# The tail of an audio tower kernel in a new order, with dummy products in TensorE's waits

## The chip, the cores and the metric

The kernel runs on one core of one Trainium2 chip. The metric is the time of one execution on the device in microseconds (us); the time of a kernel is the median of several runs. One further execution of each kernel is taken with the hardware profiler. Its *span* is the time from its first to its last instruction, and the trace comes from it.

## The reference

The input is 16 sequences of 256 steps and 64 channels. Three layers follow each other:

```python
# 1. tokenizer: depthwise convolution (5 taps, stride 2) -> 128 tokens, norm over a whole sequence, PReLU
h = prelu(batch_norm(conv(x, w) + b) * gamma + beta, alpha)
# 2. attention with L1 distances, 8 heads, on the layer norm of h
n = layernorm(h)
q, vf, vb = split(n @ wqv.T + bqv)               # per head 64 wide
k = n[:, :, None, :] * wk
a = softmax(-sum(|q[s] - k[t]|, axis=-1) / 8)     # over s, with one extra logit of zero
o = sum_heads(einsum('bsdh,bshw->bdhw', a, vf) + einsum('bdsh,bshw->bdhw', a, vb))
h = h + n + (o * sigmoid(1.702 * o)) @ fanin.T + fanin_b
# 3. six experts, the best two per token, on the layer norm of h
n = layernorm(h)
p = softmax(relu(n @ rw1 + rb1) @ rw2 + rb2); top 2 of p, softmax over the two -> weights
h = h + sum_e weight[e] * (relu(relu(n @ w1[e] + b1[e]) @ w2[e] + b2[e]) @ w3[e] + b3[e])
```

## The kernel before

The 16 sequences ("batches") are handled in eight groups `G` of two. Attention is a loop over eight *stages* `S`, one for each group, of 16 *sets* `k` each. In a set, VectorE and ScalarE each compute some of eight *pieces* of max(q - x, 0) (`relu_piece`, 128x1024 elements each) into one of three slots of the tile `D`. `act_pieces(S, k)` gives ScalarE three or four of the eight, VectorE has the rest. TensorE sums a set with 32 small products (`distances`) into four PSUM banks and frees the slot (`set_free`). PSUM has eight banks: a stage's sums lie in four of them, and everything else that happens beside it uses the other four (`side(S, j)`).

Between the sets of stage S the kernel finishes group S-1: ScalarE takes the exponentials (`exps(G, j)`, a pair of heads each), VectorE divides by their sum (`normalise`), TensorE transposes (`transpose_a`), ScalarE copies the result (`save_at`), TensorE multiplies with V (`mix`). Queries and values of group S+1 are projected there too. Each engine runs its own list of instructions in the order written by hand, and semaphores join them: an instruction that waits holds all that stand behind it on its engine.

The norm of the tokenizer is done for batches in the parts `EARLY` (0-1, 2-3, 4-7, 8-11, 12-15). For a part n VectorE runs `affine(n, 0..2)`, `prelu(n, 0..1)`, `norm_stats`, `norm_aggregate`, GpSimd the power (`norm_root`), VectorE `norm_scale`; TensorE then runs `transpose_x(n)` into bank `XT_BANK[n]`, and ScalarE `save_xt(n)`, which makes `neg_x`, the bias of the pieces. `linear_part(G)` starts a stage's sums with the linear part of the distance, 16 small products. In stage 0, part 2 (batches 4 to 7) is normed on VectorE after sets 9 to 12, transposed by TensorE after the stage, and `save_xt(2)` is done by ScalarE after set 0 of stage 1.

Behind the last set stands the *tail*. It first finishes group 7 (exponentials, normalisation, transposes of A, mixes); this stretch is called the transition here. Then a *loop* runs over twelve *units* `u`, each a pair of experts for a quarter of the batches: `first_layer(u)` on TensorE, its relu (`first_relu`, on VectorE for units 0 to 2 and on ScalarE from 3 on), `second_layer(u)`, `second_relu(u)` on ScalarE, `spread_weights(u)` (the routing weights brought onto all partitions, into bank 5), `weigh(u)` on VectorE (relu output times these weights), `third_layer(u)`, which sums the units of a quarter; its first one adds a bias with eight products. `finish(c)` adds the residual and a DMA stores the quarter. The routing itself goes in three parts `LATE` (batches 0-7, 8-11, 12-15): for a part n `project_y`, `add_residual`, the norm, `transpose_x2`, `save_x2t`, `router_first`, `router_hidden`, `router_second`, `router_in`, `router_exp`, `router_probabilities`, `router_ranks`, `router_weights`, `transpose_cw`, `save_cwt`. Part 0 runs inside stages 5 to 7, part 1 from stage 7 into the transition, part 2 behind the last mix, among the units.

In the loop before, the second layer of unit u and the first layer of unit u+3 stand ahead of the third layer of unit u-1:

```python
for u in range(len(UNITS) + 1):
    if u < len(UNITS):
        second_layer(u)
        if 3 <= u + 3 < len(UNITS) and u < 6:
            first_layer(u + 3)
    if u:
        third_layer(u - 1)
    if u < len(UNITS):
        spread_weights(u)
```

`keep_busy(bank, n)` issues n products of two constant 128x128 tiles into a bank that nobody reads then. Before, it is used at the start of the kernel and ahead of stage 0.

Of the kernel before, what the change touches and what calls it, by code (L numbers as in the profile page):

```python
# [13 lines left out]
T = T_IN // 2  # L14
NH = 8
P = 128
# [57 lines left out]
def build(nc, x_t, cols, cols2, rows, out):  # L74
    with ExitStack() as ctx:
# [112 lines left out]
        XT_BANK = (1, 7, 5, 7, 7)  # L188
# [69 lines left out]
        DVE_UNITS = 3  # L258
# [79 lines left out]
        def _(act):  # L338
# [130 lines left out]
            for S in range(NG):  # L469
                for k in range(SETS):  # L470
# [15 lines left out]
                    if S == 1 and k == 0:  # L486
                        save_xt(2)
# [14 lines left out]
                    if S == 7:  # L502
# [18 lines left out]
            save_at(NG - 1, 3)  # L521
            save_cwt(0)
            router_exp(1, 1)
            gate_last(1)
            for u in range(len(UNITS)):
                second_relu(u)
                if DVE_UNITS <= u + 3 < len(UNITS) and u < 6:
                    first_relu(u + 3)
                if u == 0:
                    router_exp(1, 2)  # L530
                if u == 1:
                    last_square(2)
                if u == 3:
                    save_cwt(1)
                    save_x2t(2)
                if u == 4:
                    router_hidden(2)
                if u == 5:
                    router_exp(2, 1)
                if u == 6:  # L540
                    router_exp(2, 2)
                if u == 8:
                    save_cwt(2)
                if 6 <= u < 9:
                    first_relu(u + 3)

        @block.vector
        def _(dve):
# [263 lines left out]
            def weigh(u):  # L812
                dve.wait_ge(h2_ready, 2 * u + 2)
                dve.wait_ge(p_psum, u + 1)
                nc.vector.tensor_tensor(flat(H2c[:, u, :, :]), flat(H2[:, u, :, :]), ps[:, 5, :],  # L815
# [51 lines left out]
            for S in range(NG):  # L867
                for k in range(SETS):
                    pieces(S, k)
                    if S == 0:  # L870
# [26 lines left out]
                        if k == 10:  # L897
                            affine(2, 2)
                            prelu(2, 0)
                        if k == 11:  # L900
                            conv_deviation(2)
                            prelu(2, 1)
                        if k == 12:
                            norm_stats(2)
# [587 lines left out]
```

## Time and profile before

| | |
|---|---|
| median of 3 runs | 663.78 us (663.42 to 664.91) |
| the profiled execution | 666.77 us |
| its span | 665.0 us |
| mean granted TensorE clock in it | 0.969 of 2.4 GHz |
| TensorE, VectorE, ScalarE, GpSimd busy | 644.1, 554.2, 533.8, 20.7 us |
| last set of distances ends | about 598.4 us |
| last mix ends | about 621.7 us |
| last third layer ends | about 662.1 us |

A granted clock of 1.00 is 2.4 GHz and 0.50 is 1.2 GHz. The names of engines in the profile are PE (TensorE, matrix products), PEld (its weight loads), DVE (VectorE), ACT (ScalarE), POOL (GpSimd) and SP (the queue that issues DMAs). Times in a timeline are microseconds from the span's start. A product of float32 operands shows as two instructions.

### The profile page before, as it was taken

How to read it: one execution, taken by the hardware profiler on the slowest of the kernel's cores; microseconds unless marked ns; L12 is line 12 of the kernel's file. 1: busy time of each engine (PE TensorE's matmuls, PEld its weight loads, DVE VectorE, ACT ScalarE, POOL GpSimd, SP SyncE). 2: the span in 40 equal slices, each digit the busy share in tenths (PEclk: the TensorE clock that was granted, in tenths of full speed). 3: DMA queues.
4: the chain of work that ended last, by engine and by line, in shares of the span. 5: the costliest groups of instructions: out<-in, count | busy, mean ns of one | idle time of the engine just before them, and what ended most of it. 6: DMA issues, size and time to landing. Idle time of an engine off the chain costs nothing.

```text
span 665.0 us, 21905 instructions
## 1 busy us (share of the span) xinstructions
PE 644.1 (97%) x9836; PEld 390.4 (59%) x9836; DVE 554.2 (83%) x1072; ACT 533.8 (80%) x793; POOL 20.7 (3%) x24
## 2 busy tenths in 40 slices
PE   8899999999999999999999999999999999995997
PEld 7556556555556655555565555655565556653764
DVE  3677999989998879989998899989979898874552
ACT  1697969997899769986999799978997799845452
POOL 2001020000100000000100000001000000010000
PEclk9699999999999999999999999999999999996896
DMA  6000000000000000000000000000000000000000
GB/s 217 1 2 2 2 2 2 3 2 2 2 2 2 2 2 2 3 2 2 2 2 2 2 3 2 2 2 3 2 3 2 2 2 2 2 2 1 1 18 16
DMA packets 3500, 5.51 MB, mean 8 GB/s; under 512 B 2256, under 2 KB 2768, under 8 KB 3280
## 3 DMA queue, kind: packets, MB, share of 16 engines
q1 hardware_dynamic: 2976, 2.73, 1.3%
q8 instruction: 77, 1.26, 0.8%
q10 hardware_dynamic: 432, 1.40, 0.6%
q14 instruction: 15, 0.12, 0.1%
HBM read 3.60 MB, written 0.52 MB: 6 GB/s over the span
## 4 chain that ended last, share of the span: by engine, by line
PE 87%; DVE 8%; ACT 3%; issue 1%; POOL 1%; DVEq 0%; ACTq 0%; POOLq 0%
PE ps L1098 62%; PE ps L1118 5%; DVE D L335 3%; PE ps L1106 3%; PE ps L1068 3%; PE ps L1076 3%; ACT D L334 2%; PE ps L1221 2%; PE ps L1032 1%; PE ps L1088 1%; PE ps L1172 1%; PE ps L1229 1%; PE ps L1081 1%; PE ps L1184 1%; DVE D L815 1%
## 5 line engine op out<-in xcount | busy, mean ns | idle before, releaser
L1098 PE MATMUL ps<-D,hot 128*32 128x256 f32 x8192 | 463.6, 381 | 2.0 <-DVE D L335 1.2
L1098 PEld LDWEIGHTS ps<-D,hot 128*32 128x32 f32 x8192 | 257.7, 110 | 191.2 <-issue 27.9
L334 ACT ACTIVATE D<-qn,neg_x 128x1024 f32<-128x1024 f32 x211 | 224.2, 1146 | 14.4 <-PE ps L1098 14.0
L334 ACT ACTIVATE D<-xc,neg_x 128x1024 f32<-128x1024 f32 x204 | 217.6, 1156 | 15.4 <-PE ps L1098 14.7
L335 DVE TENSOR_SCALAR D<-xc,neg_x 128x1024 f32<-128x1024 f32 x308 | 208.2, 748 | 1.8 <-PE ps L1098 1.2
L335 DVE TENSOR_SCALAR D<-qn,neg_x 128x1024 f32<-128x1024 f32 x301 | 203.6, 747 | 1.9 <-PE ps L1098 1.4
L389 ACT ACTIVATE A<-ps,neg_xw 128x128 f32<-128x128 f32 x128 | 45.0, 372 | 10.9 <-PE ps L1098 10.9
L718 DVE TENSOR_TENSOR V<-ps,row 128x512 f32<-128x512 f32 x32 | 20.6, 684 | 15.0 <-PE ps L1076 14.9
L1118 PE MATMUL ps<-AT,V 128*64 128x128 f32 x256 | 27.8, 298 | 0.0
L389 ACT ACTIVATION_READ_ACCUMULATOR A<-ps,neg_xw 128x1 f32 x128 | 27.3, 213 | 0.0
L1106 PE MATMUL ps<-const,A 128*128 128x128 f32 x128 | 22.6, 304 | 4.1 <-DVE A L703 4.1
L1118 PE MATMUL ps<-A,V 128*64 128x128 f32 x256 | 26.2, 285 | 0.0
L395 ACT ACTIVATE AT<-ps 128x512 f32<-128x512 f32 x32 | 19.5, 610 | 7.7 <-PE ps L1106 7.6
L1106 PEld LDWEIGHTS ps<-const,A 128*128 128x128 f32 x128 | 14.5, 149 | 17.7 <-issue 11.1
L677 DVE TENSOR_SCALAR xc<-ps,const,inv_wk 128x256 f32<-128x256 f32 x32 | 15.2, 537 | 10.3 <-PE ps L1068 7.3
L703 DVE TENSOR_TENSOR A<-A,rden 128x512 f32<-128x512 f32 x32 | 22.1, 692 | 1.1
L1118 PEld LDWEIGHTS ps<-AT,V 128*64 128x64 f32 x256 | 15.7, 144 | 11.6 <-issue 11.5
L401 ACT ACTIVATE lin_row<-ps 128x256 f32<-128x256 f32 x8 | 3.1, 383 | 23.6 <-PE ps L1081 23.5
L288 POOL TENSOR_TENSOR small<-small,minus_half 128x8 f32<-128x8 f32 (+3 forms) x6 | 10.8, 1802 | 355.8 <-DVE small L647 303.4
L815 DVE TENSOR_TENSOR D<-D,ps 128x512 f32<-128x512 f32 x12 | 8.2, 687 | 16.1 <-PE ps L1197 15.9
L1068 PE MATMUL ps<-XT,const 64*128 64x256 f32 x128 | 20.2, 435 | 0.8 <-ACT XT L352 0.8
L1076 PE MATMUL ps<-const,XT 64*128 64x512 f32 x64 | 18.1, 641 | 0.0
(151 smaller groups left out, 354.3 us busy)
## 6 DMA issues: line engine op xcount, KB each, us to landing
const<-cols SPq DMA_DIRECT2D x1, 1035.0 KB, 10.3
const<-cols ACTq DMA_DIRECT2D x1, 640.0 KB, 6.8
xc<-x_t SPq DMA_DIRECT2D x1, 520.0 KB, 8.6
row<-rows ACTq DMA_DIRECT2D x1, 512.0 KB, 8.2
out<-D SPq DMA_DIRECT2D x4, 128.0 KB, 2.0
xc<-x_t SPq DMA_DIRECT2D x2, 130.0 KB, 6.6
xc<-x_t SPq DMA_DIRECT2D x1, 260.0 KB, 8.1
row<-rows ACTq DMA_DIRECT2D x1, 213.0 KB, 4.9
```

Of the source, the lines that this page charges most:

```text
L334: return nc.scalar.activation(dst, qn[S % 2][:, :, b, :], ACT.Relu, bias=minus_x)
L335: return nc.vector.tensor_scalar(dst, qn[S % 2][:, :, b, :], minus_x, 0.0, ALU.add, ALU.max)
L389: e = nc.scalar.activation(A[:, hd, b, :], R(G)[:, hd, b * T:(b + 1) * T], ACT.Exp, scale=-0.25, bias=neg_xw[:, at, hd:hd + 1], accum_out= ...
L395: nc.scalar.activation(AT[:, 2 * j:2 * j + 2, :, :], ps[:, side(G + 1, j), :].rearrange("p (h b t) -> p h b t", h=2, b=BG), ACT.Copy).then ...
L677: ins = nc.vector.tensor_scalar(qn[G % 2][:, hd, :, :], ps[:, bank + half, k * GC:(k + 1) * GC].rearrange("p (b t) -> p b t", b=BG), cst(" ...
L703: nc.vector.tensor_tensor(A[:, hs, :, :], A[:, hs, :, :], rden[:, hs, :].unsqueeze(3).to_broadcast([P, 2, BG, T]), ALU.mult).then_inc(a_re ...
L718: ins = nc.vector.tensor_tensor(V[:, b, half, :], ps[:, bank[half], :], rw("bv")[:, 512 * half:512 * half + 512], ALU.add)
L1068: ins = nc.tensor.matmul(ps[:, bank + half, k * GC:(k + 1) * GC], wq[rows, 2 * turn + k, :], XT[rows, BG * G:BG * G + BG, :], start=(k == ...
L1076: ins = nc.tensor.matmul(ps[:, bank[half], :], XT[rows, BG * G + b, :], wv[rows, :], start=True, stop=True, skip_group_check=True)
L1098: ins = nc.tensor.matmul(R(S)[32 * g:32 * g + 32, hd, :], hot[:, hd, at:at + 32], D[:, n % SLOTS, g, hd * GC:(hd + 1) * GC], start=False, ...
L1106: ins = nc.tensor.transpose(ps[:, side(G + 1, j), n * T:(n + 1) * T], A[:, 2 * j + n // 2, n % 2, :], ident)
L1118: ins = nc.tensor.matmul(ps[C * b:C * b + C, side(G + 1), 0:T], V[:, b, d, hd * C:(hd + 1) * C], (AT, A)[d][:, hd, b, :], start=(hd == 0 a ...
```

## The change

1. Norm of part 2 (batches 4 to 7): `affine`, `prelu`, statistics and scale leave sets 9 to 12 of stage 0 for sets 0, 1 and 3 of stage 1; `transpose_x(2)` goes behind set 6 of stage 1 into bank 3 instead of bank 5, `save_xt(2)` behind set 8. `linear_part(1)` is issued in one piece. In stage 1 ScalarE takes four pieces only in set 14 and no more in sets 4 and 9.
2. `transpose_x2(1)` and `first_layer(0)` are issued ahead of the last set of the last stage; the first relu of unit 0 is ScalarE's.
3. The transition goes in the order of the exponentials, and before each transpose of A TensorE waits for the exponentials and issues four dummy products (`wait_busy`). `second_layer(0)` and `spread_weights(0)` are moved into it.
4. In the loop the second layer runs two units ahead and the first layer four; the steps of routing part 2 stand earlier (on TensorE `router_first(2)`, `router_second(2)` and `transpose_cw(2)` after units 2, 3 and 6 instead of 4, 5 and 8); four dummies stand ahead of `transpose_x2(2)`. The spreads of units 10 and 11 have banks 0 and 1 for themselves and wait for the last first relu instead of a weighing.

```diff
-        XT_BANK = (1, 7, 5, 7, 7)
+        XT_BANK = (1, 7, 3, 7, 7)
 def act_pieces(S, k):
-            four = k in (1, 2, 4, 5, 7, 8, 10, 11, 13, 14) if S == 0 else k in (4, 9, 14)
+            four = k in (1, 2, 4, 5, 7, 8, 10, 11, 13, 14) if S == 0 else k in ((14,) if S == 1 else (4, 9, 14))
+        P_BANK = {len(UNITS) - 2: 0, len(UNITS) - 1: 1}
+        def spread_psum(u):
+            return ps[:, P_BANK.get(u, 5), :]
 ScalarE
-                    if S == 1 and k == 0:
+                    if S == 1 and k == 8:
                         save_xt(2)
...
+            gate_last(0)
+            first_relu(0)
+            save_x2t(1)
             exps(NG - 1, 0)
+            router_hidden(1)
             exps(NG - 1, 1)
-            save_x2t(1)
-            gate_last(0)
+            save_cwt(0)
             exps(NG - 1, 2)
             exps(NG - 1, 3)
-            save_at(NG - 1, 0)
-            save_at(NG - 1, 1)
-            router_hidden(1)
-            save_at(NG - 1, 2)
-            save_at(NG - 1, 3)
-            save_cwt(0)
             router_exp(1, 1)
+            for j in range(4):
+                save_at(NG - 1, j)
+            router_exp(1, 2)
+            second_relu(0)
             gate_last(1)
+            first_relu(3)
+            second_relu(1)
             for u in range(len(UNITS)):
-                second_relu(u)
-                if DVE_UNITS <= u + 3 < len(UNITS) and u < 6:
-                    first_relu(u + 3)
+                if u + 2 < len(UNITS):
+                    second_relu(u + 2)
+                if u == 0:
+                    last_square(2)
+                if u + 4 < len(UNITS):
+                    first_relu(u + 4)
...
 VectorE
-                        if k == 9:
-                            affine(2, 0)
-                            affine(2, 1)
...
+                    if S == 1:
+                        if k == 0:
+                            affine(2, 0)
+                            affine(2, 1)
+                            affine(2, 2)
+                        if k == 1:
+                            prelu(2, 0)
+                            prelu(2, 1)
+                            norm_stats(2)
+                            norm_aggregate(2)
+                        if k == 3:
+                            norm_scale(2)
...
             second_scale(1)
-            first_relu(0)
+            gated_last(0)
             router_weights(0)
             normalise(NG - 1, 0)
             first_relu(1)
             normalise(NG - 1, 1)
+            router_in(1)
             first_relu(2)
             normalise(NG - 1, 2)
             normalise(NG - 1, 3)
-            gated_last(0)
-            router_in(1)
             router_probabilities(1)
+            router_ranks(1)
+            router_weights(1)
+            weigh(0)
             gated_last(1)
...
+            router_in(2)
             weigh(4)
+            router_probabilities(2)
+            router_ranks(2)
             weigh(5)
-            router_in(2)
-            router_probabilities(2)
+            router_weights(2)
             weigh(6)
             finish(1)
-            router_ranks(2)
             weigh(7)
-            router_weights(2)
 TensorE
+            def wait_busy(j):
+                pe.wait_ge(e_ready, 4 * (NG - 1) + j + 1)
+                keep_busy(side(NG, j), 4)
 def spread_weights(u):
-                if u:
+                if u in P_BANK:
+                    pe.wait_ge(h1_ready, len(UNITS))
+                elif u:
                     pe.wait_ge(h2c_ready, u)
...
-                    if S in (2, 4):
+                    if S in (1, 2, 4):
                         if k == 6:
                             pe.wait_ge(e_ready, 4 * S)
                             transpose_x(S // 2 + 2)
                         if k == 7:
                             pe.wait_ge(neg_x_ready[S // 2 + 2], 2)
-                        if k == 11:
+                        if k == 11 and S > 1:
                             weigh_x(S // 2 + 2)
...
+                        if k == 14:
+                            pe.wait_ge(v_ready, 2 * NG)
+                            transpose_x2(1)
+                            first_layer(0)
                 if S == 0:
                     pe.wait_ge(conv_var[2], 1)
-                    transpose_x(2)
                     pe.wait_ge(row_ready, 2)
                     pe.wait_ge(q_ready, 6)
-                    linear_part(1, (0, 2, 3))
-                    pe.wait_ge(neg_x_ready[2], 2)
-                    linear_part(1, (1,))
+                    linear_part(1)
...
-            pe.wait_ge(v_ready, 2 * NG)
-            transpose_x2(1)
-            first_layer(0)
             transpose_cw(0)
+            first_layer(1)
+            router_first(1)
+            wait_busy(0)
             transpose_a(NG - 1, 0)
-            first_layer(1)
+            router_second(1)
+            wait_busy(1)
             transpose_a(NG - 1, 1)
-            router_first(1)
             first_layer(2)
-            transpose_a(NG - 1, 2)
-            transpose_a(NG - 1, 3)
-            router_second(1)
-            for j in range(4):
-                mix(NG - 1, j)
             pe.wait_ge(cwt_ready[0], 2)
             pe.wait_ge(logit_read[1], 1)
+            second_layer(0)
+            wait_busy(2)
+            transpose_a(NG - 1, 2)
+            wait_busy(3)
+            transpose_a(NG - 1, 3)
+            mix(NG - 1, 0)
+            pe.wait_ge(at_ready, 4 * NG - 2)
             pe.wait_ge(pick_ready, 1)
+            spread_weights(0)
+            for j in range(1, 4):
+                mix(NG - 1, j)
+            first_layer(3)
+            second_layer(1)
+            project_y(2)
             for u in range(len(UNITS) + 1):
-                if u < len(UNITS):
-                    second_layer(u)
-                    if 3 <= u + 3 < len(UNITS) and u < 6:
-                        first_layer(u + 3)
+                if u + 2 < len(UNITS):
+                    second_layer(u + 2)
+                if u + 4 < len(UNITS):
+                    first_layer(u + 4)
                 if u:
                     third_layer(u - 1)
-                if u < len(UNITS):
+                if 0 < u < len(UNITS) - 2:
                     spread_weights(u)
+                if u == len(UNITS) - 3:
+                    spread_weights(u + 1)
+                    spread_weights(u + 2)
                 if u == 0:
-                    project_y(2)
-                if u == 2:
                     pe.wait_ge(h_ready[2], 1)
                     transpose_cw(1)
+                if u == 1:
+                    pe.wait_ge(cwt_ready[1], 2)
+                    keep_busy(4, 4)
+                    transpose_x2(2)
...
```

## Rows read from the trace of the kernel before

**Rows 1.** page of the profile, part 1: engine, busy us, share of the span

```profile
PE 644.1 (97%) x9836; PEld 390.4 (59%) x9836; DVE 554.2 (83%) x1072; ACT 533.8 (80%) x793; POOL 20.7 (3%) x24
```

**Rows 2.** busy time by stretch: us, busy us (instructions) per engine, granted TensorE clock

```profile
598.30:621.70 23.40, 16.19 (x108) 11.67 (x104) 9.22 (x32) 10.12 (x42) 0.00 (x0) 0.64 0.00 1
621.70:654.70 33.00, 30.25 (x350) 21.11 (x348) 17.92 (x59) 17.61 (x42) 1.01 (x1) 1.00 0.06 14
654.70:662.20 7.50, 6.58 (x54) 4.75 (x52) 1.40 (x3) 0.84 (x2) 0.00 (x0) 0.51 0.00 0
```

**Rows 3.** timeline, TensorE, transition: start, us, instruction, [idle before <- releaser]

```profile
591.25 7.11 PE L1098 MATMUL ps<-D,hot 128*32 128x256 f32 x128
...
598.66 0.70 PE L1172 MATMUL ps<-XT,const 64*128 64x256 f32 x4
602.43 0.61 PE L1160 MATMUL ps<-const,cw 128*36 128x128 f32 x4 [3.06 <-DVE cw L804]
...
607.51 1.11 PE L1106 MATMUL ps<-const,A 128*128 128x128 f32 x4 [1.87 <-DVE A L703]
...
621.22 0.39 PE L1118 MATMUL ps<-AT,V 128*64 128x128 f32 x4
621.43 0.39 PE L1118 MATMUL ps<-A,V 128*64 128x128 f32 x4
```

**Rows 4.** timeline, ScalarE, transition: the exponentials

```profile
598.43 0.37 ACT L389 ACTIVATE A<-ps,neg_xw 128x128 f32<-128x128 f32 x1 [9.52 <-PE ps L1098]
...
599.82 0.38 ACT L389 ACTIVATE A<-ps,neg_xw 128x128 f32<-128x128 f32 x1
```

**Rows 5.** timeline, VectorE: five pieces in stage 0, then the tail

```profile
81.14 3.40 DVE L335 TENSOR_SCALAR D<-qn,neg_x 128x1024 f32<-128x1024 f32 x5
...
599.42 0.75 DVE L809 TENSOR_SCALAR D<-ps,const 128x512 f32<-128x512 f32 x1 [5.74 <-PE ps L1172]
...
602.29 0.16 DVE L699 TENSOR_SCALAR den<-den 128x4 f32<-128x4 f32 x1
...
602.70 0.69 DVE L703 TENSOR_TENSOR A<-A,rden 128x512 f32<-128x512 f32 x1
...
643.38 0.30 DVE L780 TENSOR_TENSOR qn<-xn2x 128x144 f32<-128x144 f32 x1
...
645.09 0.18 DVE L785 TENSOR_SCALAR xn2x<-xn2x 128x24 f32<-128x24 f32 x1
...
646.75 0.18 DVE L792 TENSOR_TENSOR xn2x<-xn2x 128x24 f32<-128x24 f32 x1
...
648.67 0.18 DVE L804 TENSOR_TENSOR cw<-xn2x,cw 128x24 f32<-128x24 f32 x1
```

**Rows 6.** timeline, TensorE, from stage 0 into stage 1

```profile
103.74 1.14 PE L1088 MATMUL ps<-lin_row,spread 32*128 32x256 f32 x12
105.16 1.13 PE L1088 MATMUL ps<-lin_row,spread 32*128 32x256 f32 x4 [0.28 <-ACT neg_x L357]
...
121.81 3.66 PE L1098 MATMUL ps<-D,hot 128*32 128x256 f32 x64 [0.82 <-ACT D L334]
```

**Rows 7.** TensorE: a fall of the clock in stage 2, and eight dummy products

```profile
231.70:235.10 3.40, 3.40 (x36) 1.68 (x32) 2.78 (x5) 1.83 (x2) 0.00 (x0) 0.52 0.00 0
...
231.24 5.35 PE L1098 MATMUL ps<-D,hot 128*32 128x256 f32 x64
...
27.13 2.05 PE L1229 MATMUL ps<-ones,mean_w 128*128 128x128 f32 x16
```

**Rows 8.** timeline, TensorE, loop: one unit at full, a third layer at half clock

```profile
627.27 0.66 PE L1184 MATMUL ps<-D,const 64*64 64x256 f32 x8
627.86 0.70 PE L1172 MATMUL ps<-XT,const 64*128 64x256 f32 x4
628.39 1.00 PE L1221 MATMUL ps<-const,D 64*128 64x64 f32 x16
...
656.92 1.97 PE L1221 MATMUL ps<-const,D 64*128 64x64 f32 x16
```

More of the change, by code:

```diff
@@ L510, in _ @@
                             router_exp(0, 2)
+            gate_last(0)
+            first_relu(0)
+            save_x2t(1)
             exps(NG - 1, 0)
+            router_hidden(1)
             exps(NG - 1, 1)
-            save_x2t(1)
-            gate_last(0)
+            save_cwt(0)
             exps(NG - 1, 2)
             exps(NG - 1, 3)
-            save_at(NG - 1, 0)
-            save_at(NG - 1, 1)
-            router_hidden(1)
-            save_at(NG - 1, 2)
-            save_at(NG - 1, 3)
-            save_cwt(0)
             router_exp(1, 1)
+            for j in range(4):
+                save_at(NG - 1, j)
+            router_exp(1, 2)
+            second_relu(0)
             gate_last(1)
+            first_relu(3)
+            second_relu(1)
             for u in range(len(UNITS)):
-                second_relu(u)
-                if DVE_UNITS <= u + 3 < len(UNITS) and u < 6:
-                    first_relu(u + 3)
+                if u + 2 < len(UNITS):
+                    second_relu(u + 2)
                 if u == 0:
-                    router_exp(1, 2)
+                    last_square(2)
+                if u + 4 < len(UNITS):
+                    first_relu(u + 4)
+                if u == 0:
+                    save_cwt(1)
                 if u == 1:
-                    last_square(2)
-                if u == 3:
-                    save_cwt(1)
                     save_x2t(2)
+                if u == 2:
+                    router_hidden(2)
                 if u == 4:
-                    router_hidden(2)
+                    router_exp(2, 1)
                 if u == 5:
-                    router_exp(2, 1)
+                    router_exp(2, 2)
                 if u == 6:
-                    router_exp(2, 2)
-                if u == 8:
                     save_cwt(2)
-                if 6 <= u < 9:
-                    first_relu(u + 3)
         @block.vector
@@ L986, in _ @@
             normalise(NG - 1, 3)
-            gated_last(0)
-            router_in(1)
             router_probabilities(1)
+            router_ranks(1)
+            router_weights(1)
+            weigh(0)
             gated_last(1)
-            router_ranks(1)
-            weigh(0)
             add_residual(2)
@@ L995, in _ @@
             norm_centre(LATE[2], late_centred[2])
+            last_variance(2)
+            second_scale(2)
             weigh(1)
-            router_weights(1)
-            last_variance(2)
             weigh(2)
-            second_scale(2)
             weigh(3)
             finish(0)
+            router_in(2)
             weigh(4)
+            router_probabilities(2)
+            router_ranks(2)
             weigh(5)
-            router_in(2)
-            router_probabilities(2)
+            router_weights(2)
             weigh(6)
             finish(1)
-            router_ranks(2)
             weigh(7)
-            router_weights(2)
             weigh(8)
@@ L1101, in distances, with keep_busy @@
                 ins.then_inc(set_free, 1)
+            def keep_busy(bank, n):
+                for _ in range(n):
+                    nc.tensor.matmul(ps[:, bank, 0:P], mean_w[:], ones[:], start=True, stop=True)
+            def wait_busy(j):
+                pe.wait_ge(e_ready, 4 * (NG - 1) + j + 1)
+                keep_busy(side(NG, j), 4)
             def transpose_a(G, j):
@@ L1224, in third_layer @@
                 ins.then_inc(y_psum, 1)
-            def keep_busy(bank, n):
-                for _ in range(n):
-                    nc.tensor.matmul(ps[:, bank, 0:P], mean_w[:], ones[:], start=True, stop=True)
             pe.wait_ge(pool_step, 2)
@@ L1411, in _ @@
-                if u == 4:
-                    router_first(2)
-                if u == 5:
+                if u == 1:
+                    pe.wait_ge(cwt_ready[1], 2)
+                    keep_busy(4, 4)
+                    transpose_x2(2)
+                if u == 2:
+                    router_first(2)
+                if u == 3:
                     router_second(2)
-                if u == 8:
+                if u == 6:
                     transpose_cw(2)
-                if 6 <= u < 9:
-                    first_layer(u + 3)
```

15 lines of the change are left out of this document (2 added, 13 removed).

## The prediction

> **What bounds the kernel now.** I read the page's head first: of the span of 665.0 us in the table above TensorE is busy 97% [rows 1]. Where an engine is busy 97% of the time, only three things can shorten the kernel: less TensorE work, fewer of its few waits, or a faster clock for it. So the second view was the busy time by stretch [rows 2]. From the end of the last set of distances to the last mix (598.3 to 621.7, the transition) TensorE is busy 16.19 of 23.40 us at a mean granted clock of 0.64. In the loop over the twelve expert units it is busy 30.25 of 33.00 us at 1.00, then 6.58 of 7.50 us at 0.51, that is at 1.2 instead of 2.4 GHz. Everything before 598 is 7 stages of TensorE without a gap, and stage 0 with small ones. The third view was TensorE's timeline. In the transition it shows an idle 3.06 us before the transposes of the routing weights, then 1.87 us before a transpose of A [rows 3]; after the first of these the clock is at half. The timelines of ScalarE and VectorE say why it idles: the four transposes of A each wait for exponentials (one `exps` is 1.39 us from its first instruction to the next one's [rows 4]) and a normalisation of 1.1 us (602.29 to 603.39 [rows 5]), while TensorE has only short work to put between.
>
> The profiled execution took 666.77 us, 1.8 outside its span, and lies 3.0 us above the median of the runs, 663.78. I work out the change in microseconds against the span and take it off the median.
>
> **Part 1: the norm of batches 4 to 7 moves from stage 0 to stage 1.** On TensorE nothing is saved: four transposes move from the end of stage 0 behind set 6 of stage 1. But before, they stood ahead of `linear_part(1)`, which was split because bank 5 was the transposes' target; its 16 instructions took from 103.74 to 106.22, with 0.28 us idle and the last four drawn out over 1.06 us [rows 6]. Unsplit, the same 16 should run in about 1.1 us (12 of them are 1.14 us as it is). So the boundary gives 1.3 to 1.4 us. Set 4 of stage 1 also waited 0.82 us for ScalarE [rows 6]; ScalarE now loses one piece there (some 1.05 us, four pieces being 4.3) and the 1.3 us of `save_xt(2)`, so that wait goes. On VectorE stage 0 loses and stage 1 gains about 5.2 us of norm work (21 instructions in the same places of its timeline, 0.2 to 0.4 us each, with a step's gap behind), and stage 1 gets two pieces more (5 pieces are 3.40 us [rows 5], so 0.67 each). Walking it: VectorE's first set of stage 1 starts at about 97.3 instead of 100.5 (its queue before it is shorter, `save_q` waits for TensorE's projection until 95.3), then affine 1.85, PReLU, statistics 2.05, scale 1.05 and the extra piece bring set 4 to 120.0, where TensorE would want it at 119.25. So TensorE's wait for ScalarE comes back as one of 0.75 us for VectorE, and 0.2 at set 5. The scheduled waits (end of `exps` for bank 3 by 131.3, the negated x by 136.2, both before TensorE asks at 133.2 and 138.4) cost nothing; what is queued behind them on TensorE is set 8, which had no slack to lose if they came late. **Part 1: -1.0 us** (bounds: -2.1 if VectorE keeps ahead, +1.0 if each norm step lands on TensorE).
>
> **Part 2: the transition.** Three things change. First, `transpose_x2(1)` and `first_layer(0)` move ahead of the last set: the last set then ends 1.0 us later, at 599.3, as the transposes took 0.36 us (598.30 to 598.66) and a first layer is 0.64 in a row of them [rows 3]. Their inputs (V saved, x2 scaled) are there at 593.7, and set 14 ends at 594.8. Second, VectorE does `router_weights(0)` before the first relu it used to wait 5.7 us for; it is done near 596.2, so the 3.06 us wait of `transpose_cw(0)` goes. Third, TensorE works in the order of the exponentials, with four dummy products after each of their arrivals. Milestones, with each instruction as long as in the timelines of before: weights transposed 599.9, `first_layer(1)` 600.5, `router_first(1)` 601.1; `exps` 0 ends 600.8, `router_hidden` on ScalarE until 601.65, `exps` 1 603.0, `save_cwt` 604.1, `exps` 2 605.5, `exps` 3 606.85. Each is followed by a normalisation of 1.1 us, so the transposes of A can start at 602.0, 604.1, 607.1 and 608.2 and end by 602.6, 604.7, 607.7 and 609.2. Between stand `router_second`, `first_layer(2)`, `second_layer(0)`. Four dummies are about 0.95 us at full clock (16 instructions, eight products, took 2.05 us [rows 7]) and lie beside the normalisation of 1.1 us, so at full clock they cost nothing but the last: the third block, begun 0.45 us late behind `second_layer(0)`, still ends before its normalisation, and only the fourth runs over, by 0.45 us. At half clock, 1.6 us, each would cost 0.5. Mixes: at full clock four instructions every 0.22 us [rows 3], 0.87 per pair of heads, so with `spread_weights(0)` between them (0.3) the last mix ends at 609.2 + 3.5 + 0.3 = 613.0. Before: 621.7. **Part 2: -8.7 us**, most of it the idle time (7.2 us) and the mixes at half clock.
>
> Does the clock stay up? In my walk TensorE has no idle over 0.3 us between 599.3 and 613. The trace shows that being busy by the page is not all: it fell to half in the middle of a stage at 231.7 with TensorE busy throughout [rows 7], after products with 8 moving columns; and in the transition itself it stayed at half through transposes and router products until full mixes had run. The new order has transposes and narrow router products too, but wide products (the dummies, the first and second layers) in between. The Trainium skill ("TensorE: Matmul & The Clock Gate", Part 4) says that the full clock does not engage for transposes; the trace agrees in so far as the clock stayed at half through them. By that rule the dummies and layers alone would have to hold it; where they don't, the time is that of the second rival.
>
> **Part 3: the loop.** TensorE's work in the old loop at full clock is 30.25 + 6.58/1.83 = 33.9 us (the third layer's 16 instructions take 1.00 at full and 1.97 us at half clock [rows 8], with overlap between groups 1.83). Of it one second layer (0.6) and one spread (0.3) move ahead of the mixes' end, and four dummies before `transpose_x2(2)` add 0.95: 33.9 again. Waits: running the second layer two units ahead and the first four ahead takes ScalarE's relus off the path except at the start, where second layers 2 and 3 and first layer 5 wait some 0.9 us in all. VectorE's weighing (a product over as many elements as the first relu's 0.75 us [rows 5]) lies beside the next second and first layer (0.66 + 0.70 us, 1.1 with their overlap [rows 8]), until `router_ranks(2)` (643.38 to 645.3, 1.9 us) and `router_weights(2)` (646.75 to 648.85, 2.1 us [rows 5]) stand in its queue: ranks hold `weigh(5)` for 0.3 us of TensorE, weights hold `transpose_cw(2)` 0.85 us. The last bias waits for `finish(2)` 0.5 us as before (0.59). Idle in all 2.6 us. The two own banks free the last two spreads from waiting: they run straight behind the third-last, their only new wait (the last first relu) is fulfilled some 5 us earlier, and the last two weighings lie beside the bias products, which removes the 0.85 us wait of the last third layer. So the loop is 36.5 us at full clock, from 613.0 to 649.5, against 40.5. **Part 3: -4.0 us.** The store adds its 2.8 us as before.
>
> **The clock at the end.** Before, it fell at 654.7, after a 0.59 us wait, with bias products and no more first layers. The new end has the same mixture, so I expect it to fall again, with about 1.5 to 3 us of work left: +1.5 us (bounds: 0 if it holds, +3.5 if it falls at the last wait).
>
> Sum: -1.0 - 8.7 - 4.0 + 1.5 = -12.2. The span becomes 652.8, the profiled time 654.6, the median 663.78 - 12.2 = **651.6 us**.
>
> **Rivals.**
> 1. *The end and the stage are kinder* (0.12): the clock holds to the end (-1.5), and the fall at 231.7 does not come (TensorE's set there took 5.35 instead of 3.66 us [rows 7]), as stage 1 shifts everything. 648.4 us. For it: the fall depends on what a stretch holds; against: the same sequence of products is still there.
> 2. *The clock falls inside the transition* (0.15). Then its transposes, layers and router products double and the dummies run past the normalisations, 0.5 us each: about +4 us, 655.6 us. For it: stretches of transposes and 12-column products; against: no idle.
> 3. *The loop gains nothing* (0.13): waits on VectorE take the place of those removed, as it has the same work and the spreads of units 1 to 9 still share one bank. 651.6 + 4.0 = 655.6 us.
> 4. *VectorE bounds stage 1* (0.08): part 1 is +1 instead of -1: 653.6 us. For it: VectorE is busy 35 of 40 us there and gets 6.5 us more.
> 5. *Slower than before* (0.04): the clock, once fallen in the transition, stays at half in the loop. A unit with its first layer is then about 4.5 us (2 x 2.4, less overlap) instead of 2.4, +2.1 each; with the 4 us of rival 2, (12.2 - 4)/2.1 = 4 units at half clock undo the gain; from the fifth the kernel is slower. Eight units give 651.6 + 4 + 17 = 672 us. Against: the old loop, of the same products, held full clock for 34 us.
>
> The forecast itself has 0.48; its own range is 650 to 653.5. **Range**: from rival 1 down to 648.0, and up past rivals 2 and 3 to 656.5. A measurement of this kernel can tell about 0.2% (1.3 us) from no change; all cases but the fifth are beyond it: faster 0.95, within 0.01, slower 0.04.
>
> **What would show it.** The boundary of stage 0: `linear_part(1)` in one run of 1.1 us. Stage 1: the 0.82 us wait before set 4 now on VectorE. Transition: last distance near 598.3 (599.3 less part 1), last mix 13.7 us later, granted clock 1.00 throughout. Loop: 36 to 38 us with waits at `transpose_cw(2)` and the last bias. The prediction is wrong if the clock row shows halves between the last set and the last mix, or if the weighings stand behind router steps in the chain.

## The result, and the profile after

The changed kernel takes 661.54 us (median of 16 executions, 655.27 to 662.95) against 664.74 us of the kernel before in the same series (16 executions, 663.42 to 667.04). The ratio of the means is 0.9927, with a 95% interval from 0.9901 to 0.9953: 4.8 us less by the ratio, 3.2 by the two medians. The forecast was 12.2 us less, 651.6 us, and the range ended at 656.5. The direction came as forecast, the size did not.

The sixteen executions fall into two kinds that no median shows, called short and long here: six took 655.3 to 656.8 us at a mean granted clock of 0.985, ten took 661.4 to 663.0 us at 0.969 to 0.974. The profiled one is of the short kind (656.75 us, span 655.0). By its trace alone the forecast would have looked nearly right. Two further traces of the same kernel, taken later, are of the long kind (spans 660.7 and 659.7), and so the experiments had to explain why the common execution is long.

Part 1 of the page after, short kind (compare [rows 1]):

```profile
PE 641.2 (98%) x9876; PEld 390.1 (60%) x9876; DVE 554.4 (85%) x1073; ACT 531.7 (81%) x792; POOL 20.5 (3%) x24
```

The boundary of stage 0 and stage 1 on TensorE's timeline (start, us, instruction, idle before):

```profile
102.57 1.15 PE L1095 MATMUL ps<-lin_row,spread 32*128 32x256 f32 x16
103.64 10.89 PE L1105 MATMUL ps<-D,hot 128*32 128x256 f32 x192
...
119.54 3.66 PE L1105 MATMUL ps<-D,hot 128*32 128x256 f32 x64 [0.68 <-DVE D L340]
```

`linear_part(1)` now runs in one piece of 1.15 us where [rows 6] had 2.5, and the wait before set 4 is there again, 0.68 us, but now it is VectorE that comes late. Both stand in the prediction.

The transition:

```profile
592.47 3.66 PE L1105 MATMUL ps<-D,hot 128*32 128x256 f32 x64
596.06 0.61 PE L1177 MATMUL ps<-const,cw 128*36 128x128 f32 x4
...
597.82 1.16 PE L1113 MATMUL ps<-ones,mean_w 128*128 128x128 f32 x8
598.90 0.66 PE L1123 MATMUL ps<-const,A 128*128 128x128 f32 x4
...
602.78 1.16 PE L1113 MATMUL ps<-ones,mean_w 128*128 128x128 f32 x8
604.13 0.66 PE L1123 MATMUL ps<-const,A 128*128 128x128 f32 x4 [0.19 <-DVE A L709]
604.62 1.06 PE L1113 MATMUL ps<-ones,mean_w 128*128 128x128 f32 x8
...
609.84 0.39 PE L1135 MATMUL ps<-A,V 128*64 128x128 f32 x4
```

The 3.06 and 1.87 us waits of [rows 3] are gone; one of 0.19 us is left, each block of dummies takes 1.06 to 1.16 us beside a normalisation, and from the last set's end to the last mix's it is 14.0 us where it was 23.4. The same stretches as in [rows 2], first for the short kind (columns: us; busy us of PE, PEld, DVE, ACT, POOL; granted clock; DMA):

```profile
596.10:610.10 14.00, 13.81 (x144) 10.82 (x140) 10.22 (x37) 10.18 (x43) 0.00 (x0) 1.00 0.01 3
610.10:618.20 8.10, 7.43 (x75) 4.67 (x72) 3.09 (x10) 5.26 (x13) 1.01 (x1) 1.00 0.00 0
618.20:621.70 3.50, 3.50 (x22) 2.33 (x22) 0.51 (x1) 0.93 (x3) 0.00 (x0) 0.51 0.00 0
621.70:645.40 23.70, 21.13 (x255) 15.08 (x251) 11.08 (x34) 11.05 (x26) 0.00 (x0) 1.00 0.06 12
645.40:652.10 6.70, 6.64 (x56) 6.28 (x54) 0.83 (x2) 0.00 (x0) 0.00 (x0) 0.51 0.11 22
```

The transition is at full clock. The loop takes 42.0 us, more than the 40.4 before, though TensorE has hardly more to do in it: the clock falls to half at 618.2 for 3.4 us, and at 645.4 until the kernel's end. TensorE is busy 38.7 of the 42.0 us, so its waits come to 3.3.

### The profile page after: what moved, and what is told of

Same layout as the page of the kernel before. It is cut to its first block, busy times and chain, and to the rows that moved or that the text cites. A ratio compares the mean times of both kernels' runs of the same rounds, so it can differ in the third digit from the quotient of the medians.

```text
span 655.0 us, 21982 instructions
## 1 busy us (share of the span) xinstructions
PE 641.2 (98%) x9876; PEld 390.1 (60%) x9876; DVE 554.4 (85%) x1073; ACT 531.7 (81%) x792; POOL 20.5 (3%) x24
## 4 chain that ended last, share of the span: by engine, by line
PE 91%; DVE 7%; issue 1%; ACT 1%; POOL 0%; DVEq 0%; ACTq 0%; POOLq 0%
PE ps L1105 66%; PE ps L1135 5%; DVE D L340 4%; PE ps L1075 3%; PE ps L1123 3%; PE ps L1083 3%; PE ps L1240 2%; PE ps L1113 2%; PE ps L1039 1%; PE ps L1095 1%; PE ps L1189 1%; PE ps L1088 1%; PE ps L1229 1%; PE ps L1066 1%; PE ps L1201 1%
## 5 line engine op out<-in xcount | busy, mean ns | idle before, releaser
L724 DVE TENSOR_TENSOR V<-ps,row 128x512 f32<-128x512 f32 x32 | 20.6, 684 | 13.2 <-PE ps L1083 13.1
L1135 PE MATMUL ps<-AT,V 128*64 128x128 f32 x256 | 26.4, 284 | 0.0
L1123 PE MATMUL ps<-const,A 128*128 128x128 f32 x128 | 20.9, 286 | 0.2 <-DVE A L709 0.2
```

The costliest lines, as they stand in the source:

```text
L724: ins = nc.vector.tensor_tensor(V[:, b, half, :], ps[:, bank[half], :], rw("bv")[:, 512 * half:512 * half + 512], ALU.add)
L1123: ins = nc.tensor.transpose(ps[:, side(G + 1, j), n * T:(n + 1) * T], A[:, 2 * j + n // 2, n % 2, :], ident)
L1135: ins = nc.tensor.matmul(ps[C * b:C * b + C, side(G + 1), 0:T], V[:, b, d, hd * C:(hd + 1) * C], (AT, A)[d][:, hd, b, :], start=(hd == 0 a ...
```

## The experiments

**The changed kernel again (three labels).** No edit.

> The changed kernel once more, for the granted clock of each execution. Ten of its sixteen executions so far took 661.4 to 663.0 us at a mean clock of 0.969 to 0.974, six took 655.3 to 656.8 us at 0.985, and the profiled one (span 655.0) was of the second kind, with the clock whole through the transition. Theory A (the clock falls inside the transition in the long executions, rival 2): two kinds again, 5 to 6 us apart, the mean clock of the long kind lower by 0.012, that is 16 us more at half clock. Theory B (another engine or wait differs by execution): the time differs at the same mean clock.

Measured: 662.72 us (12 executions, 656.72 to 663.04), ratio 0.994 [0.9918, 0.9962]. Seven executions lie from 662.7 to 663.0 at 0.968 to 0.973, three from 659.0 to 660.2 at 0.977, two at 656.7 and 656.8 at 0.985: three kinds rather than two, ordered by the clock, so theory B falls. The trace was again of the short kind, so only the tie between time and clock is shown here, not the place.

> The changed kernel for its trace alone. The profiled executions so far were both of the short kind (span 655.0, half clock for 6.8 us at the start, 3.4 us in the loop and from 645.5 to the end). If this one is of the long kind (span about 661, mean clock 0.968 to 0.973), theory A wants the additional half-clock time in the transition (596 to 610); theory C wants it in the loop, from some point between 620 and 640 to the end, with the transition whole.

> The same kernel and question once more, to have one trace of each kind: theory A half clock in the transition, theory C half clock in the second half of the loop.

Measured: 662.62 us (span 660.7, clock 0.969) and 661.52 us (span 659.7, clock 0.973), both long. The stretches of again2, and behind them the last one of again3:

```profile
598.20:612.30 14.10, 13.91 (x146) 10.86 (x142) 10.33 (x37) 10.21 (x43) 0.00 (x0) 1.00 0.01 2
612.30:640.60 28.30, 26.30 (x270) 18.11 (x270) 11.85 (x39) 15.48 (x37) 1.01 (x1) 0.94 0.05 10
640.60:657.90 17.30, 16.90 (x130) 13.45 (x128) 3.59 (x6) 1.68 (x4) 0.00 (x0) 0.50 0.04 9
...
634.50:656.90 22.40, 21.77 (x152) 16.79 (x152) 4.63 (x9) 3.85 (x9) 0.00 (x0) 0.50 0.06 13
```

The transition is the same in both kinds, 14.0 to 14.1 us at full clock. Theory A, the second rival of the prediction, falls. The loop ends at half clock in both kinds, for 6.7 us in the short one and for 17.3 and 22.4 us in the long one. That is not the whole difference: against the short trace again2 lost 3.7 us in the loop and 1.7 us by a fall of the clock in stage 2, at 231.0, and again3 lost 4.3 us in the loop and nothing in stage 2. What TensorE did before and after the fall in again2:

```profile
634.60 0.70 PE L1189 MATMUL ps<-XT,const 64*128 64x256 f32 x4
635.81 1.11 PE L1240 MATMUL ps<-const,D 64*128 64x64 f32 x16 [0.51 <-DVE D L821]
636.75 0.38 PE L1216 MATMUL ps<-cwT_b,pick_b 36*128 36x256 bf16 x2
637.83 0.40 PE L1177 MATMUL ps<-const,cw 128*36 128x128 f32 x2 [0.70 <-DVE cw L810]
638.16 0.66 PE L1201 MATMUL ps<-D,const 64*64 64x256 f32 x8
638.75 0.70 PE L1189 MATMUL ps<-XT,const 64*128 64x256 f32 x4
639.29 1.00 PE L1229 MATMUL ps<-const,xn2x 36*128 36x64 f32 x8
640.35 1.77 PE L1240 MATMUL ps<-const,D 64*128 64x64 f32 x16
641.90 0.63 PE L1216 MATMUL ps<-cwT_b,pick_b 36*128 36x256 bf16 x2
642.46 1.13 PE L1201 MATMUL ps<-D,const 64*64 64x256 f32 x8
643.52 1.97 PE L1240 MATMUL ps<-const,D 64*128 64x64 f32 x16
```

(A bias shows as eight instructions and is four products; the description of the kernel counts it as eight.) The two waits for VectorE, 0.51 and 0.70 us, are those that the prediction placed there (0.3 and 0.85 us, for ranks and weights of the last routing part). Behind them stand the last first layer (638.75), a bias and a third layer, and then nothing but second and third layers, spreads and one more bias until 657.9; the clock does not come back. In again3 it fell at 634.5, at the second of these waits, and stayed at half until 656.9, although a first layer came behind it there too (636.27). In the short kind the clock held through the same waits and fell at 645.4, after a 0.74 us wait.

**The changed kernel without dummies.**

```diff
 def wait_busy(j):
     pe.wait_ge(e_ready, 4 * (NG - 1) + j + 1)
-    keep_busy(side(NG, j), 4)
...
-    keep_busy(4, 4)
```

> The changed kernel without its twenty dummy products; the waits stay. Theory A: without them TensorE idles about 1 us before each of the four transposes of A, the clock falls in the transition in nearly every execution, and nearly all are of the long kind, median 661 to 663 us. Rival (the dummies only cost time, the clock falls elsewhere): the two kinds stay as they are, each 1 to 2 us shorter, since the four dummies in the loop (0.95 us at full, 1.75 at half clock) are gone.

Measured: 660.9 us (6 executions, 659.64 to 662.31), ratio 0.994 [0.9921, 0.9959]. Its trace, from the last set to the last third layer:

```profile
595.90:600.80 4.90, 2.90 (x18) 1.68 (x19) 2.85 (x9) 4.64 (x22) 0.00 (x0) 1.00 0.01 3
600.80:604.20 3.40, 3.30 (x16) 1.50 (x16) 1.38 (x6) 3.40 (x18) 0.00 (x0) 0.50 0.01 2
604.20:610.70 6.50, 5.30 (x74) 4.40 (x74) 5.81 (x24) 2.14 (x6) 0.00 (x0) 1.00 0.00 0
610.70:634.90 24.20, 22.26 (x248) 14.80 (x248) 12.14 (x39) 14.10 (x35) 1.01 (x1) 1.00 0.03 7
634.90:655.10 20.20, 19.76 (x142) 16.00 (x140) 3.59 (x6) 3.13 (x7) 0.00 (x0) 0.50 0.06 14
```

Without the dummies the clock does fall in the transition, at 600.8, but comes back after 3.4 us, and the transition takes 14.8 us instead of 14.0. So in the traces the sixteen dummies there are worth 0.8 us. Of the 9.3 us that the transition gained, nearly all is the order. In the times the twenty dummies are worth nothing that can be told: 660.9 us without them, 661.5 and 662.7 with them, ratios 0.994, 0.9927 and 0.994. Neither expectation holds in full: the long kind is not made in the transition, and all six executions lie within 2.7 us, three near 659.7 and three near 662.2, with none of the short kind.

**The changed kernel without the four dummies in the loop.**

```diff
 if u == 1:
     pe.wait_ge(cwt_ready[1], 2)
-    keep_busy(4, 4)
     transpose_x2(2)
```

> The changed kernel without the four dummies ahead of the transposes of x2 in the loop. They took 0.99 to 1.94 us, and the clock fell once right at their start. If they only cost: 1 to 2 us less in all kinds, with the fall in the second half of the loop as it is. If they hold the clock up: falls near 620 in all executions, and 1.5 us more.

Measured: 661.13 us (7 executions, 654.47 to 669.91), ratio 0.9936 [0.9914, 0.9958]. The kinds are there as before; one execution took 669.9 us at a clock of 0.957, for which there is no trace. The profiled one has no fall near 620, and its loop took 38.1 us, the last 3.5 at half:

```profile
611.70:646.30 34.60, 31.28 (x358) 21.79 (x356) 15.50 (x45) 17.15 (x41) 1.01 (x1) 1.00 0.06 12
646.30:649.80 3.50, 3.50 (x36) 3.35 (x32) 0.00 (x0) 0.00 (x0) 0.00 (x0) 0.50 0.02 5
```

So the dummies there do not hold the clock in this trace, they cost about 1 us. On the median nothing can be told. This trace also gives an estimate of the loop at full clock: 38.1 less the 1.5 us or so lost in those 3.5 us, some 36.6 us, and 37.5 with the dummies. Its waits come to 3.3 us, as in the first trace.

**Transition and norm of the change, loop in the order of before.**

```diff
-P_BANK = {len(UNITS) - 2: 0, len(UNITS) - 1: 1}
+P_BANK = {}
...
-if u + 2 < len(UNITS):
-    second_layer(u + 2)
-if u + 4 < len(UNITS):
-    first_layer(u + 4)
+if 0 < u < len(UNITS):
+    second_layer(u)
+if u < 6:
+    first_layer(u + 3)
...
-    keep_busy(4, 4)
...
+if 6 <= u < 9:
+    first_layer(u + 3)
```

The steps of routing part 2 go back to their old places too.

> Parts 1 and 2 of the change (norm, transition) with the loop in the order of before: second layer of its own unit, first layer three ahead, routing steps of part 2 where they were, one bank for all spreads, no dummies in the loop. Traces of the changed kernel show the transition done 9.3 us sooner than before in executions of both kinds, and a loop of 42.0 to 45.6 us against 40.4 before. Theory C (the new loop order takes the gain back, through half clock in its second half): the first 9 us stay and the loop is near 40: 654 to 657 us in most executions, 5 to 7 us below the changed kernel's 662. Rival D (any loop that follows a shorter transition loses it, since the clock then falls elsewhere): 660 us or more, with two kinds as before.

Measured: 656.01 us (5 executions, 653.31 to 656.42), ratio 0.9861 [0.984, 0.9881]. The intervals of this and of the changed kernel do not meet: with the old loop the change is worth twice as much. Its trace:

```profile
598.00:612.10 14.10, 13.91 (x146) 10.86 (x142) 10.32 (x37) 10.20 (x43) 0.00 (x0) 1.00 0.01 2
612.10:643.40 31.30, 29.08 (x334) 20.40 (x332) 14.08 (x43) 16.68 (x39) 1.01 (x1) 1.00 0.06 13
643.40:651.40 8.00, 7.15 (x60) 5.36 (x56) 1.38 (x2) 0.84 (x2) 0.00 (x0) 0.50 0.01 3
```

The loop takes 39.3 us, 8.0 of them at half clock, where the new one has 17.3 to 22.4 in the long kind. In the old order the first layers of units 9 to 11 stand in units 6 to 8 of the loop, so the last one comes a unit later. Theory C holds for the loop of the change as a whole, and rival D falls. The four dummies alone are not the cause, as no_four shows (661.1 us); the order of the layers and the places of the routing steps were not tried apart. TensorE's waits in this loop come to 3.1 us (39.3 less 29.08 and 7.15 busy), no more than the 3.3 of the new order.

**The transition alone**, on the kernel before, with the old loop.

> Part 2 of the change alone (transition), on the kernel before, with its loop order. The traces give the transition 9.4 us less. If the parts add, and part 1 is worth nothing in the median (norm_only measured 0.999 of before): 655 to 656 us, as old_loop's 656.0. If part 1 is worth the 1.8 us that the traces show up to the last set: 657.5 us.

Measured: 656.7 us (6 executions, 655.21 to 659.12), ratio 0.988 [0.9856, 0.9903]. This part carries nearly the whole gain of old_loop: the two ratios, 0.9861 and 0.988, cannot be told apart, so that nothing of part 1 shows beside it. The time lies between the two that were expected, 656 and 657.5, and does not decide between them.

**The norm alone**, on the kernel before.

```diff
-XT_BANK = (1, 7, 5, 7, 7)
+XT_BANK = (1, 7, 3, 7, 7)
-four = ... if S == 0 else k in (4, 9, 14)
+four = ... if S == 0 else k in ((14,) if S == 1 else (4, 9, 14))
```

and the moves of the first item of the change.

> The kernel before with part 1 of the change alone (norm of batches 4 to 7 in stage 1, ScalarE's pieces, bank 3). From the profile of the changed kernel, where stage 1 has reached the same set 1.7 us earlier: -1.7 us against before. If VectorE were the bound in stage 1 in most executions: within 0.5 us of before. The fall of the clock in stage 2, which was there in the profile of before (1.7 us) and not in that of after, should come in some executions and not in others.

Measured: 664.85 us (12 executions, 662.07 to 665.42), ratio 0.999 [0.9976, 1.0003]: nothing that can be told from no change. Its trace reaches the start of stage 1 at 104.0 (before: 106.2, before_again: 106.4), loses 0.9 us of it in stage 1, half of that to the transposes that moved there, and then has the fall of the clock in stage 2, at 230.8. The same two stretches of norm_only, from 228 and from 232:

```profile
228.00:232.00 4.00, 4.00 (x46) 3.04 (x49) 1.98 (x6) 4.00 (x5) 0.00 (x0) 0.85 0.00 0
232.00:236.00 4.00, 4.00 (x44) 1.77 (x36) 1.15 (x2) 0.88 (x2) 0.00 (x0) 0.72 0.02 4
```

**The kernel before again**, for a trace of its common kind.

> The kernel before, for its trace. Its profiled execution was 3 us above the median, with a mean clock of 0.969; most of its executions have 0.974 and 664.3 us. If this one is of that kind: the fall in stage 2 (3.4 us at half, 1.7 us lost) should be missing, and the rest be the same: half clock from 603.6 for 17 us in the transition, and 7.5 us at the end.

Measured: 664.95 us (span 663.2, clock 0.970). The fall in stage 2 is missing:

```profile
228.00:232.00 4.00, 4.00 (x45) 3.29 (x44) 1.71 (x6) 2.78 (x4) 0.00 (x0) 1.00 0.00 0
232.00:236.00 4.00, 4.00 (x64) 1.91 (x56) 2.70 (x5) 2.58 (x3) 0.00 (x0) 1.00 0.02 4
```

So 663.2 us is the span of before without that fall and of norm_only with it. By their times most executions of before are without it (18 of 23 took under 665.1 us, and the first trace, with it, 666.77), and most of norm_only are with it (10 of 12 took over 663.5 us; without the fall its span would be some 661.5). That would be where the 1.5 us of part 1 went. It is read from times, not from a trace of each, and why the fall should come oftener is open.

**Dummies in the waits of the new loop.**

```diff
+LOOP_BUSY = {5: 1, 6: 3, 8: 2, 9: 2, 10: 4, 11: 2, 12: 0}
...
+if u >= 5:
+    if u == 5:
+        pe.wait_ge(logit_read[2], 1)
+    if u == 8:
+        pe.wait_ge(cwt_ready[2], 2)
+    if u != 7:
+        keep_busy(4, LOOP_BUSY[u])
 if u:
     third_layer(u - 1)
...
 if u == 6:
+    keep_busy(4, 3)
     transpose_cw(2)
```

> The changed kernel with dummies in the waits of the loop's second half: 1 ahead of the third layer of unit 4, 3 of unit 5, 3 ahead of the last transposes of the routing weights, 2, 2, 4 and 2 ahead of the third layers of units 7 to 10. At full clock about 1 us of them lies outside waits. Theory C with the waits as the cause of the fall: the clock holds to the end in most executions, 652 to 655 us. If it falls although TensorE never idles there (what it runs counts, not that it runs): 662 us and more, as the dummies take twice as long at half clock.

Measured: 657.06 us (5 executions, 656.21 to 658.36), ratio 0.9886 [0.9868, 0.9904]. The clock held from the transition to 650.6, then 3.1 us at half were left:

```profile
612.30:650.60 38.30, 37.45 (x404) 27.26 (x402) 15.55 (x45) 17.16 (x41) 1.01 (x1) 1.00 0.05 12
650.60:653.70 3.10, 3.09 (x32) 2.90 (x28) 0.00 (x0) 0.00 (x0) 0.00 (x0) 0.50 0.00 0
```

This is the changed kernel, order and all, with seventeen dummies more and the two semaphore waits that clear their bank, and the long kind is gone: all five lie within 2.2 us, below all but the short executions of the changed kernel. It is 2 us more than expected: in the profiled execution the clock fell in stage 2 too, and once more at the end, where no wait stood ahead of it. The dummies fill the waits, and they are wide products besides (128x128, where a third layer has 64x64); which of the two held the clock is not separated here.

**Old order, own banks for the last two spreads, dummies in the last waits** (the best version), as an edit of old_loop.

```diff
-P_BANK = {}
+P_BANK = {len(UNITS) - 2: 0, len(UNITS) - 1: 1}
...
+if u >= 9:
+    pe.wait_ge(cwt_ready[2], 2)
+    keep_busy(4, {9: 1, 10: 3, 11: 1, 12: 3}[u])
 if u:
     third_layer(u - 1)
...
 if u == 8:
+    keep_busy(4, 2)
     transpose_cw(2)
```

> The kernel of old_loop (parts 1 and 2 of the change, loop in the order of before) with own banks for the last two spreads and dummies in the waits of the last third of the loop: 2 ahead of the last transposes of the routing weights, 1, 3, 1 and 3 ahead of the third layers of units 8 to 11. In old_loop's trace the clock fell at 643.4 and the last 8 us of TensorE ran at half. Theory C: held by work in the waits, the clock stays whole longer, 652 to 654.5 us against old_loop's 656.0. Rival (the products of the end are too narrow whatever stands in the waits): it falls at the same place, and the dummies cost, 656 to 658 us.

Measured: 653.63 us (5 executions, 651.55 to 654.42), ratio 0.9822 [0.9799, 0.9846], better than both kernels. The loop took 37.1 us, at full clock to its end:

```profile
597.70:611.80 14.10, 13.91 (x146) 10.87 (x142) 10.32 (x37) 10.21 (x43) 0.00 (x0) 1.00 0.01 2
611.80:648.90 37.10, 36.10 (x408) 26.18 (x406) 15.43 (x45) 17.52 (x41) 1.01 (x1) 1.00 0.06 12
```

and this is how its end looks, where [rows 8] and the trace of again2 had half-clock layers of 1.97 us:

```profile
641.23 0.66 PE L1200 MATMUL ps<-D,const 64*64 64x256 f32 x8
641.82 0.94 PE L1112 MATMUL ps<-ones,mean_w 128*128 128x128 f32 x6
642.68 1.10 PE L1228 MATMUL ps<-const,xn2x 36*128 36x64 f32 x8
...
646.93 0.94 PE L1112 MATMUL ps<-ones,mean_w 128*128 128x128 f32 x6
647.80 1.11 PE L1239 MATMUL ps<-const,D 64*128 64x64 f32 x16
```

The old end waited 0.59 us for `finish(2)` and 0.85 for the last weighing. Dummies stand in both places. At full clock throughout, the loop of old_loop would take some 36.1 us (an estimate: 39.3 less the 3.2 that its last 8.0 us lost), so the dummies made the loop about 1.0 us longer and gave back about 3.2 by the clock. The own banks are part of this run and were not tried alone, so how the gain divides between them and the dummies is not shown.

## Why the prediction was wrong

The steps in us, against the common kind of either kernel (before_again to again2, and in brackets before to after; ends of stretches on TensorE):

| | forecast | measured |
|---|---|---|
| start of stage 1 (part 1) | -1.3 to -1.4, and four transposes (0.6) moved away | -2.4 (-2.6) |
| the rest of stage 1 (part 1) | +0.3 to +0.4, and the transposes back | +0.9 (+0.9) |
| clock in stage 2 | 0 | +1.7 (-1.7): again2 has the fall and before_again not, before has it and after not |
| last set one microsecond later | +1.0 | +1.1 (+1.1) |
| transition | -9.7 (with the row above -8.7) | -9.3 (-9.4) |
| loop, with the clock at its end | -2.5 | +5.6 (+1.6) |
| span | -12.2 | -2.4 (-10.0) |

**Part 1** was right in its mechanism (one run of `linear_part`, the wait passed from ScalarE to VectorE) and 0.5 to 0.7 us too small in size: -1.5 and -1.7 measured by the end of stage 1. What it lacked stands in stage 0, whose last set TensorE began 0.4 to 0.6 us earlier than before. Its own terms for stage 1 (0.82 us out, 0.75 and 0.2 in) add up to +0.13 and not to the +0.3 or more that its total needs; measured, small waits made it 0.5. In norm_only's median nothing can be told from no change, which the prediction had not seen: it took 1 us off the sum for it.

**Part 2** held: from the end of the last set to each transpose the walk was right within 0.3 us, and to the last mix within 0.4 us (14.1 for 13.7); the clock stayed whole in all four traces of the change, and 8.2 us came of the forecast 8.7. Rival 2, a fall in the transition, did not come in the changed kernel. Without the dummies it did come, in the one trace of no_dummies, behind waits of 1.11 and 0.90 us, but the clock was back after 3.4 us. The Trainium skill ("TensorE: Matmul & The Clock Gate", Part 4) says that the full clock does not engage for transposes. Here transposes of 0.60 to 0.66 us between dummies and layers did not take it away: the granted clock was 1.00 over all 14 us. No run here has transposes alone.

**Part 3 and the clock at the end** is the step that failed. The term was written as -4.0 us at full clock, and +1.5 us for a fall as late as before, bounded at +3.5 by a fall at the last wait. The clock term is what was mis-sized: with the loop at about 37.5 us at full clock (the estimate from no_four), it is about 4.5 us in the short kind (37.5 to 42.0) and about 8.1 in the common long kind (37.5 to 45.6).

The -4.0 was off as well. At full clock the new loop is 3 us less than the old one as it ran, so 1 us was lacking: the waits were 3.3 us and not the 2.6 of the sum, as third layers wait twice 0.26 us for a weighing that was held to be off the path, and the last bias 0.74 us. And about 3.0 of the 4.0 us were only the half-clock time of the old end, taken off by counting its 6.58 us as 6.58/1.83. What is left for the new order itself is nothing: by the same estimate the old order takes some 36.1 us at full clock (old_loop, waits 3.1 us) and the new one without its four dummies 36.6 (no_four, waits 3.3 us). So the waits that it removed came back elsewhere, and the clock fell earlier.

The prediction argued that "the new end has the same mixture" as the old one. It has not: behind the last first layer the new order runs six third layers, two second layers and two biases, the old one four, three and one. In two traces where the clock held until then, the last first layer stands 15.5 us before the end of the loop in the new order (after, 636.65 of 652.1) and 13.2 in the old (old_loop, 638.21 of 651.4). In again2 it is 19 us (638.75 of 657.9), part of it the half clock itself. Once the clock had fallen in this end it did not come back in any trace. The prediction had even placed the two waits of VectorE that precede the early fall, and priced them as idle time alone (1.15 us forecast, 1.21 measured), not as what they may do to the clock. That the order of the loop brings the early fall is shown by old_loop, and that dummies take it away by loop_dummies; that it is the thinner mixture, rather than where the waits stand, is argued and not shown.

**The range** was made from one trace. It bounded each cost by the nearest row but took the place of the fall as fixed, and the same kernel has it at 634.5, 640.6 or 645.4 in different executions. One sign was there: the profiled execution of before lay 3 us above the median, which the prediction noted and did not use.

What stays open: why one execution holds the clock through the two waits for VectorE in the second half of the loop and another does not. The falls come at moments that differ between executions of one kernel, in again2 later and in again3 earlier against the same instruction, and no run here sets that moment. Also open is the one execution of no_four at 669.9 us, and whether the old order would be better than the new with equal care: held_end against loop_dummies has both the order and the places of the dummies different.

## What to carry to other kernels

Compare the old and the new order of a stretch at the same clock before forecasting a gain from the order: here the reordered loop had as much waiting as the old one (3.3 and 3.1 us), and ran 17 to 22 us at half clock in the common executions where the old order ran 8. Count what TensorE runs towards the end and where it waits, and not only that it is busy. Dummies are worth trying in the waits ahead of such an end, rather than everywhere: seventeen in the loop brought the changed kernel to 657.1 us, and ten, with own banks for two spreads, the kernel with the old loop from 656.0 to 653.6, while the twenty of the change gave 0.8 us in the trace of the transition and nothing that can be told in the times. And take several traces, or at least each execution's clock, before believing one: a median can lie 6 us from the profiled execution.

## What the runs showed of the hardware that was not expected

One kernel had three kinds of executions, at mean clocks of 0.985, 0.977 and 0.968 to 0.973 and 656.7, 659.0 to 660.2 and 662.7 to 663.0 us. Of the 5.7 and 4.7 us by which the two long traces exceed the short one, 3.7 and 4.3 lay in the loop, with its last 17.3 and 22.4 us at half clock. The clock fell in the middle of a stage, at 229.5 to 231.5, in eight of the thirteen traces and not in the others, with TensorE busy for all of the 3.4 us that it lasted, and cost 1.7 us each time (a set of 5.35 us where it is 3.66). TensorE busy to 98% of a stretch (16.90 of 17.30 us, again2) can be at half clock throughout.
